# The seam between two sequences of a fused attention and dense kernel: next keys, next chunks and the last outputs in another order

**Trace summary.** The page is one execution under the profiler, slowest core; times in us unless marked ns, Lnnn a source line. Parts: engine busy times, 40 slices in busy tenths (PEclk is TensorE's granted clock), DMA queues, the critical chain, the costliest instruction groups (busy, mean ns, idle before and its releaser), DMA issues.

```text
span 1602.0 us, 21741 instructions; the slowest of 8 cores (1585.2 to 1602.0 us)
## 1 busy us (share of the span) xinstructions
PE 1537.7 (96%) x7360; PEld 712.5 (44%) x7360; DVE 823.6 (51%) x1602; ACT 436.7 (27%) x814; POOL 348.4 (22%) x285
## 2 busy tenths in 40 slices
PE   7999999999999999999976999999999999999995
PEld 3444444444444444445432444444444454444442
DVE  5646545221336576564874454322225656756567
ACT  4553443222112112221343244222211211212121
POOL 0316811510100110111232570350020101101011
PEclk9999999999999999999988999999999999999998
DMA  8998797123433334435788479512252343444441
GB/s 246 235 255 261 225 217 200 45 66 106 129 94 72 85 99 108 93 89 125 157 209 218 119 184 249 145 53 79 79 159 63 84 109 81 92 114 91 92 104 53
DMA packets 226557, 211.66 MB, mean 132 GB/s; under 512 B 176528, under 2 KB 176528, under 8 KB 226448
## 3 DMA queue, kind: packets, MB, share of 16 engines
q1 hardware_dynamic: 198112, 133.19, 35.2%
q10 hardware_dynamic: 19264, 44.05, 8.9%
q0 software_dynamic: 9072, 33.03, 6.5%
HBM read 122.16 MB, written 45.09 MB: 104 GB/s over the span
## 4 chain that ended last, share of the span: by engine, by line
PE 71%; DVE 9%; DMA 6%; ACT 5%; issue 5%; SPq 2%; POOL 1%; ACTq 1%; DVEq 0%; POOLq 0%
PE ps L859 7%; PE ps L861 7%; PE ps L860 7%; PE ps L894 6%; PE ps L882 5%; PE ps L881 5%; PE ps L880 5%; PE ps L819 5%; PE ps L818 5%; PE ps L820 5%; PE ps L840 4%; PE ps L842 4%; PE ps L844 4%; DMA qt<-qn 2%; SPq L498 1%
## 5 line engine op out<-in xcount | busy, mean ns | idle before, releaser
L860 PE MATMUL ps<-kg,qb 128*128 128x512 bf16 (+3 forms) x640 | 219.2, 347 | 0.0
L859 PE MATMUL ps<-kg,qb 128*128 128x512 bf16 (+3 forms) x640 | 219.2, 347 | 0.0
L861 PE MATMUL ps<-kg,qb 128*128 128x512 bf16 (+3 forms) x640 | 218.9, 347 | 0.0
L759 POOL TENSOR_TENSOR yy<-xc,yy 128x1024 f32<-128x1024 f32 x31 | 72.8, 2348 | 669.9 <-ACT yy L1071 669.9
L882 PE MATMUL ps<-v,pt 128*128 128x512 bf16 x544 | 206.2, 379 | 0.0
L881 PE MATMUL ps<-v,pt 128*128 128x512 bf16 x544 | 206.2, 379 | 0.0
L880 PE MATMUL ps<-v,pt 128*128 128x512 bf16 x544 | 206.2, 379 | 0.0
L894 PE MATMUL ps<-wfb,qt 128*128 128x512 bf16 x512 | 124.9, 401 | 41.3 <-DMA qt<-qn 40.8
L950 ACT ACTIVATE stc<-stc,c 128x1 f32<-128x1 f32 x96 | 28.2, 294 | 392.4 <-DVE stc L1301 205.0
L1212 DVE TENSOR_TENSOR kg<-ps,kg 128x512 bf16<-128x512 f32 x64 | 44.0, 689 | 155.5 <-ACT kg L1000 155.4
L1049 ACT ACTIVATE row<-row,stc 128x1024 f32<-128x1024 f32 (+7 forms) x48 | 43.1, 898 | 243.8 <-DVE stc L1279 243.8
(11 more groups left out here) (181 smaller groups left out, 2736.2 us busy)
## 6 DMA issues: line engine op xcount, KB each, us to landing
ring<-wv_s ACTq DMA_DIRECT2D x56, 512.0 KB, 4.6
qb<-q_s SPq DMA_DIRECT2D x32, 512.0 KB, 4.5
xc<-x POOLq DMA_DIRECT2D x31, 512.0 KB, 4.9
out<-yy POOLq DMA_DIRECT2D x31, 512.0 KB, 5.6
ring<-h_s ACTq DMA_DIRECT2D x28, 512.0 KB, 3.6
xin<-x SPq DMA_DIRECT2D x24, 512.0 KB, 5.4
wv_s<-vso SPq DMA_DIRECT2D x4, 1792.0 KB, 10.1
q_s<-ko SPq DMA_DIRECT2D x12, 512.0 KB, 5.9
```

Of the source, the lines that this page charges most:

```text
L859: T.matmul(ps[:, 0:w], qh, kh, start=(j == 0), stop=False)
L860: T.matmul(ps[:, 0:w], qh, kl, start=False, stop=False)
L861: t = T.matmul(ps[:, 0:w], ql, kh, start=False, stop=(j == EC - 1 and k + 1 < len(ws)))
```

**Old kernel.**

| what | value |
|---|---|
| time, median of 3 runs | 1598.78 us (1597.54 to 1599.31) |
| span of the profiled execution, slowest core | 1602.0 us |
| PE (TensorE matmul) busy | 1537.7 us, 96% |
| DVE (VectorE) busy | 823.6 us, 51% |
| ACT (ScalarE) busy | 436.7 us, 27% |
| POOL (GpSimd) busy | 348.4 us, 22% |
| share of the chain of waits: PE | 71% |
| share of the chain of waits: DVE, DMA | 9%, 6% |
| dense matmuls (L894): busy, idle before them | 124.9 us, 41.3 us |

**Task.**

```python
x = L0_attn_x                                    # [16, 2048, 1024] float32
# attention on the normalized input
h = _layernorm(x)
q, k, v = h @ WQ.T, h @ WK.T, h @ WV.T
scores = q @ k.T / 32                            # causal, softmax over the keys
x = x + _layernorm(softmax(mask(scores)) @ v)
# dense layer on the normalized sum, quantized to 8 bits per row
n = _layernorm(x)
n = n * rsqrt(mean(n * n) + 1e-6)
scale = 127 / max(max(abs(n)), 1e-5)
n = clip(round(n * scale), -128, 127) / scale
x = x + _layernorm(n @ (w_int8 * weight_scale).T + bias)
```

**Modification.** On TensorE the keys units 0 and 1 of the second sequence move from behind the dense layer of block 14 to ahead of it; unit 2 stays ahead of the dense layer of block 15. The chunks 0 to 3 of the second sequence are loaded, normalized and transposed one step earlier, and chunks 4 and 5 are transposed in step 15 ahead of the transpose for block 14's dense layer, not behind it. The loads of four `ring` buffers move behind the transpose for block 15's dense layer. VectorE and ScalarE get a written-out end of the sequence: block 13's output is taken inside block 14's arithmetic, block 15's quantized rows come directly behind those of block 14, then keys units 0 and 1, the chunks 6 and 7, block 14's output, keys units 2 and 3, and last block 15's output. One unit more (`N_TAIL + 1`) is so taken out of the second sequence's own loop on those two engines.

```diff
@@ -276,8 +276,8 @@
 
 
 
-    STAT_AT = [{0: 6, 1: 7, 9: 8, 12: 9}, {0: 7, 8: 8, 12: 9}]
-    HIGH_AT = [{0: 6, 2: 7, 10: 8, 13: 9}, {1: 6, 2: 7, 9: 8, 13: 9}]
+    STAT_AT = [{0: 6, 1: 7, 9: 8, 12: 9}, {8: 8, 12: 9}]
+    HIGH_AT = [{0: 6, 2: 7, 10: 8, 13: 9}, {9: 8, 13: 9}]
 
     SPILL_AT = {7: [0, 1], 8: [2, 3], 10: [4, 5], 11: [6, 7]}
 
@@ -323,12 +323,12 @@
                     yield ("AV", s, i, 1), 7 if i % 2 else 3
                 if nxt and i == NCH:
                     yield ("KG", s + 1, 0, 0, 2), 0
+                if nxt and i == NCH - 1:
+                    yield ("KG", s + 1, 0, 0, 0), 0
+                    yield ("KG", s + 1, 0, 0, 1), 0
                 if i >= 1:
                     yield ("FF", s, i - 1, 0), 4
                     yield ("FF", s, i - 1, 1), 5
-                if nxt and i == NCH - 1:
-                    yield ("KG", s + 1, 0, 0, 0), 0
-                    yield ("KG", s + 1, 0, 0, 1), 0
 
     bank, before = {}, {}
     count, last = [0] * 8, {"kg": 3, "sc": 1}
@@ -457,7 +457,7 @@
             if m >= 2:
                 wait_lo(SY, s, m - 2)
             elif s:
-                wait_full(SY, "AV", s - 1, NCH - 4, 1)
+                wait_full(SY, "AV", s - 1, NCH - 5, 1)
             if s and m in (8, 9):
                 wait_full(SY, "SC", s - 1, NCH - 1, len(pieces(NCH - 1)) - 1)
             c = ORD[m]
@@ -488,6 +488,8 @@
             if m >= 8 and (h == 0 if s else m in (9, 11)):
                 x = c if s else m - 9
                 SY.wait_ge(g_t, sums_before(s, 0) + 4 * x + 4)
+            if s and m == 0:
+                wait_full(SY, "AV", s - 1, NCH - 4, 1)
             if m == 8:
                 SY.wait_ge(v_cp, s + 1)
                 wait_spilled(SY, s, 3)
@@ -631,21 +633,26 @@
 
                 if nxt and NCH - 4 <= i < NCH:
                     load_h_up(i - NCH + 4, s + 1)
-                if nxt and i == NCH - 3:
+                if nxt and i == NCH - 4:
                     load_x(s + 1, 0)
                     load_x(s + 1, 1)
+                if nxt and i == NCH - 3:
+                    for m in range(2):
+                        transpose(s + 1, m)
+                        load_x(s + 1, m + 2)
                 if nxt and i == NCH - 2:
-                    transpose(s + 1, 1)
-                    load_x(s + 1, 3)
-                if nxt and i == NCH - 1:
+                    for m in range(2, 4):
+                        transpose(s + 1, m)
+                        load_x(s + 1, m + 2)
                     spill(s + 1, 0)
                     spill(s + 1, 1)
-                    transpose(s + 1, 3)
-                    load_x(s + 1, 5)
+                if nxt and i == NCH - 1:
                     spill(s + 1, 2)
-                if nxt and i == NCH:
-                    for e in range(H_UP, EC):
-                        load_ring(item["KG", s + 1, 0, 0, e])
+                    spill(s + 1, 3)
+                    transpose(s + 1, 4)
+                    load_x(s + 1, 6)
+                    transpose(s + 1, 5)
+                    load_x(s + 1, 7)
                 if n_pieces(i + 1) > 1:
                     if i:
                         transpose_q(s, i - 1)
@@ -655,18 +662,9 @@
                         transpose_p(s, i + 1)
                     if i:
                         transpose_q(s, i - 1)
-                if nxt and i == NCH - 3:
-                    transpose(s + 1, 0)
-                    load_x(s + 1, 2)
-                if nxt and i == NCH - 2:
-                    transpose(s + 1, 2)
-                    load_x(s + 1, 4)
-                if nxt and i == NCH - 1:
-                    transpose(s + 1, 4)
-                    load_x(s + 1, 6)
-                    spill(s + 1, 3)
-                    transpose(s + 1, 5)
-                    load_x(s + 1, 7)
+                if nxt and i == NCH:
+                    for e in range(H_UP, EC):
+                        load_ring(item["KG", s + 1, 0, 0, e])
                     spill(s + 1, 4)
 
         for h in range(2):
@@ -733,6 +731,12 @@
             then(GP.tensor_tensor(t4, b21[:, 0], t2, ALU.subtract))
             GP.tensor_tensor(t4, t4, b21[:, 1], ALU.add).then_inc(g_t, 1)
 
+        def staged_lo(s, m):
+            GP.wait_ge(a_hi, s * NCH + m + 1)
+            t = ln_buf(s, m)
+            GP.tensor_tensor(t[:, :, 1], x_buf(s, m).rearrange("p (h c) -> p h c", h=2),
+                             t[:, :, 0], ALU.subtract).then_inc(g_lo, 1)
+
         def load_xr(s, i):
             GP.dma_start(out=residual(s, i), in_=x_d[s, TAU[i] * 128:(TAU[i] + 1) * 128, :]
                         ).then_inc(xr_in[i % 2], 16)
@@ -755,6 +759,8 @@
                 t = s * NCH + i
                 if t + 1 == NSEQ * NCH:
                     break
+                if s + 1 < NSEQ and i == NCH - 3:
+                    staged_lo(s + 1, 5)
                 GP.wait_ge(a_z, t + 1)
                 GP.tensor_tensor(yy, xc[i % 2], yy, ALU.add).then_inc(g_o, 1)
                 GP.wait_ge(g_o, t + 1)
@@ -766,14 +772,8 @@
                 GP.dma_start(out=out_d[s, TAU[i] * 128:(TAU[i] + 1) * 128, :],
                             in_=yy).then_inc(o_out, 16)
                 if s + 1 < NSEQ:
-                    for c in {NCH - 5: (0, 1), NCH - 4: (2, 3),
-                              NCH - 3: (4, 5)}.get(i, ()):
-
-                        GP.wait_ge(a_hi, (s + 1) * NCH + c + 1)
-                        ln_c = ln_buf(s + 1, c)
-                        GP.tensor_tensor(ln_c[:, :, 1],
-                                        x_buf(s + 1, c).rearrange("p (h c) -> p h c", h=2),
-                                        ln_c[:, :, 0], ALU.subtract).then_inc(g_lo, 1)
+                    for m in {NCH - 6: (0, 1), NCH - 5: (2, 3), NCH - 4: (4,)}.get(i, ()):
+                        staged_lo(s + 1, m)
         SYN = nc.gpsimd
         SYN.wait_ge(o_out, 16 * (NSEQ * NCH - 1))
 
@@ -928,12 +928,12 @@
                         attend(s, i, h)
                 if nxt and i == NCH:
                     keys(s + 1, 0, 0, 2)
+                if nxt and i == NCH - 1:
+                    keys(s + 1, 0, 0, 0)
+                    keys(s + 1, 0, 0, 1)
                 if i >= 1:
                     dense(s, i - 1, 0)
                     dense(s, i - 1, 1)
-                if nxt and i == NCH - 1:
-                    keys(s + 1, 0, 0, 0)
-                    keys(s + 1, 0, 0, 1)
 
 
     def act():
@@ -1111,7 +1111,7 @@
                 norm(0, m)
         for s in range(NSEQ):
             for g in range(2):
-                for h, e in kg_units(g)[N_TAIL if s and not g else 0:]:
+                for h, e in kg_units(g)[N_TAIL + 1 if s and not g else 0:]:
                     kg_step(s, g, h, e)
                 for k in range(7):
                     for c in range(4):
@@ -1121,7 +1121,7 @@
                         if g == 0 and k in CHUNK_UNDER and c == 1:
                             norm(s, CHUNK_UNDER[k])
             nxt = s + 1 < NSEQ
-            for i in range(-1, NCH + 2 if nxt else NCH - 1):
+            for i in range(-1, NCH - 1):
                 K = n_pieces(i + 1)
                 if 0 <= i - 1 < NCH:
                     stat_1(s, i - 1)
@@ -1135,21 +1135,27 @@
                     stat_3(s, i - 1)
                 if K > 1:
                     probabilities(s, i + 1)
-                if nxt and i == NCH - 3:
-                    norm(s + 1, 0)
+                if nxt and i in (NCH - 4, NCH - 3):
+                    norm(s + 1, 2 * (i - NCH + 4))
+                    norm(s + 1, 2 * (i - NCH + 4) + 1)
                 if nxt and i == NCH - 2:
-                    norm(s + 1, 2)
-                if nxt and i == NCH:
-                    kg_step(s + 1, 0, 0, 0)
-                if nxt and i in (NCH - 3, NCH - 2):
-                    norm(s + 1, 1 + 2 * (i - NCH + 3))
-                if nxt and i == NCH - 1:
                     norm(s + 1, 4)
-                    norm(s + 1, 5)
-                if nxt and i == NCH:
-                    kg_step(s + 1, 0, 0, 1)
-                    kg_step(s + 1, 0, 0, 2)
-            if not nxt:
+            if nxt:
+                stat_1(s, NCH - 2)
+                norm(s + 1, 5)
+                finish(s, NCH - 3)
+                stat_3(s, NCH - 2)
+                stat_1(s, NCH - 1)
+                stat_3(s, NCH - 1)
+                kg_step(s + 1, 0, 0, 0)
+                kg_step(s + 1, 0, 0, 1)
+                norm(s + 1, 6)
+                norm(s + 1, 7)
+                finish(s, NCH - 2)
+                kg_step(s + 1, 0, 0, 2)
+                kg_step(s + 1, 0, 0, 3)
+                finish(s, NCH - 1)
+            else:
                 stat_1(s, NCH - 2)
                 stat_3(s, NCH - 2)
                 stat_4(s, NCH - 3)
@@ -1448,21 +1454,38 @@
                     for k in range(1, K):
                         score_out(s, i + 1, k)
                     row_max(s, i + 1)
-                    if nxt and i in (NCH - 3, NCH - 2):
```

(40 more changed lines are left out.)

**Outcome.** The kernel now needs 1.1% less time.

The changed kernel took 1583.67 us (median), the kernel before 1599.05 us beside it; the ratio is 0.9888, with a 95% interval of 0.9855 to 0.9922.

A forecast was written before the change was run, and what follows sets the result against it. TensorE was taken as bound by two dense-input waits ending the first sequence, at most 25.4 us recoverable with slower matmuls. 1598.8 - 17 + 1 for earlier staging gave about 1582 us, range 1573 to 1593.

The forecast's parts named there:

- Two keys units fill the wait before block 14: TensorE, end of first sequence: two units of 5.2 us each fill the 8.22 us wait, which goes whole.
- The two waits as separate terms of a sum: Before blocks 14 and 15: the 8.22 us wait goes whole, the 12.69 us wait shrinks to 6 us.
- Block 15's rows: VectorE, end of first sequence: 15.6 us of work, started right behind block 14's rows, ends at about 839 to 841.
- The landing of block 15's transpose: SyncE queue: takes 6.5 to 9 us, not 16; block 15's dense layer starts near 847, with 6 us idle left.
- The ring loads "among the traffic": SyncE queue: block 15's transpose waited 16 us behind other traffic, ring loads among it, which now come later.
- 0 to 3 us of cost before block 13's dense layer: Earlier staging may cost this ahead of that layer, which already waits 1.22 us; 1 us entered the sum.
- The total of 17 us: Gain on the path from block 15's dense layer starting near 847, not 863.7.
- The rival: One queue: transposes of chunks 2 to 5 delay last steps some 5 us each, about 1605 us; chance of slower 0.04.

**Why the prediction was right.**

The prediction said 1582 us (1573 to 1593), faster, by 17 us. Measured: 1583.67 us against 1599.05, ratio 0.9888 (0.9855 to 0.9922). The main cause of the outcome is that TensorE no longer stands idle for the transposed inputs of the last two dense layers of the first sequence. On the slowest core those waits, ahead of the layers of blocks 14 and 15, were 8.22 and 12.69 us before and are 0.00 and 0.45 us after, and the matmuls behind them run in 3.6 us, not 5.9. Putting single parts back shows which part carries which wait.

- **Two keys units fill the wait before block 14: right.** That layer was said to start with no wait and to run at full speed, and it did. With the units alone put back behind it, the changed kernel waits 7.9 to 9.0 us there and wins little (ratio 0.9958).
- **The two waits as separate terms of a sum: right only because the whole change was made.** The units alone, put into the kernel before, gave 0.9989 (0.9977 to 1.0002): the idle time moved to block 15, which then waited 10.9 to 14.6 us.
- **Block 15's rows, said to be ready at 839 to 841 us: met at 840.84, by luck.** Everything lies 5.7 us later on the measured core than on the one that the forecast was read from, as the last attention ended at 827.1 and not at 821.4 us. Counted from there, block 14's rows came after 2.5 us, as forecast (1.6 to 3.6), but block 15's after 13.7 us and not after 17.6 to 19.6. The forecast had VectorE take 15.6 us for them, as in the kernel before; it took 11.3 us, as three steps that had stood beside GpSimd's and ScalarE's work on chunks no longer did (their rows are in the last section). In the kernel before the rows ended 24.1 us after the last attention. With chunks 6 and 7 put ahead of them in the changed kernel they ended 20.5 to 22.5 us after it, and block 15 waited 5.0 to 7.1 us again.
- **The landing of block 15's transpose, taken as 6.5 to 9 us with 6 us of idle time left: the second term that was mis-sized.** It took 3.0 us on the slowest core, with the DMA engines idle ahead of it (share 0.00 from 834 to 841 us). The forecast so had block 15's dense layer start 25.6 us after the last attention; it started after 19.4 us, and the three keys units and block 14's layer alone take 19.2 us. The idle time left is 0.45 us there and at most 2.1 us on any core, and what it waits for is a PSUM bank that VectorE frees, not the transpose.
- **The ring loads "among the traffic" that slowed it: right for the kernel before, wrong for the changed one.** Moved behind in the kernel before, alone, they are worth the whole second wait (ratio 0.9957; 0.0 to 1.4 us of wait left). Moved back ahead in the changed kernel they cost nothing (0.9899 against 0.9888), since the copies of chunks 4 and 5 are now through the queue early and the loads are too.
- **0 to 3 us of cost before block 13's dense layer, of which 1 us went into the sum: about 1 us, one layer earlier.** Block 13's layer waited 1.2 to 1.9 us before and 1.0 to 2.4 us after. Block 12's waited 0.0 to 0.7 us before and 0.9 to 1.7 us after, and its average is 1.1 to 1.3 us in each of the four kernels with the earlier staging, against 0.1 to 0.3 us in the four without it.
- **The total of 17 us, taken from the slowest core: right by luck, as two errors cancel.** That core, number 3, gained 24.3 us from the start of block 13's dense layer to the end of block 15's (62.2 to 37.9 us), 7 more than forecast, since the forecast left 6 us of idle time and perhaps slow matmuls behind it. But its second wait, 12.69 us, was the longest of the eight; six cores had 5.7 to 6.7 us, and won about 17 us. Which core ends last changes from execution to execution, and block 13's layer began anywhere from 797.9 to 810.1 us over the cores of the kernel before, so the kernel's time moved by what most cores won.

The rival, that transposes of the chunks ahead of others in one queue would delay the last steps and give about 1605 us, did not come: the queue's early copies fell into time in which nothing that TensorE wanted was behind them. The 1 us ahead of block 12's layer is not that either: its transpose took 6.1 us to land on core 1 in both kernels, and was issued later.

The units and the ring loads moved in the kernel before, without the rest, still leave the stretch from block 13's layer to the end of block 15's at 48.5 to 50.0 us, where the whole change makes it 37.6 to 40.4. These last 10 us fall into two parts. From the start of block 13's layer to that of block 14's it takes 29.3 us on average without the rest, 24.6 us with the whole change and 24.3 us with the whole change and block 15's rows late. So some 5 us lie ahead of block 14's layer and not with the late rows; 2.8 to 3.8 us of them are a keys unit's wait for chunk 3's transpose, which the earlier staging takes away. The rest lies behind block 14's layer, where late rows alone cost about 6.5 us. No kernel left out the earlier staging alone, so its share is argued from these waits and not shown.

**What to carry to other kernels.**

When an engine waits twice in a row for results of the same chain, filling the first wait alone moves it into the second: here the two units alone gave a ratio of 0.9989, and together with an earlier second result they were worth the difference between 0.9958 and 0.9888. Read the chain of the last wait back to the engine that makes the data and to what stands ahead of it in the DMA queue, and look at the same wait on every core before it is priced from the slowest one. The worth of a single reordering depends on the others: four loads moved behind a transpose were worth 7 us in one order of the queue and nothing in another.

**What the hardware showed that was not expected.**

A DMA transpose of 128x1024 bfloat16 from SBUF to SBUF (block 15's) landed 3.0 to 3.1 us after its issue on all cores when the DMA engines had been idle. It took 4.2 to 6.4 us in the kernel before with the four ring loads moved behind it; on core 1, with 5.3 us, the DMA share was 1.20 in the 4 us before its issue. Right behind these four loads of 512 KB it took 8.5 to 9.2 us on six cores, 13.4 and 16.0 us on the other two; why these two differ is open. Its instruction held the SyncE queue for 1.2 us, 1.3 to 1.8 us and 3.7 to 7.6 us in the three cases. Block 14's, in the kernel before at a DMA share of 1.03, held it for 2.07 us, so the share alone doesn't set this.

Some VectorE instructions took several times their usual length, each beside a GpSimd `TENSOR_TENSOR`. VectorE of the changed kernel (0.74 us for the same line 13 us later):

```profile
822.84 2.61 DVE L1341 TENSOR_SCALAR dd<-xc,stc 128x1024 f32<-128x1024 f32 x1
...
836.08 0.74 DVE L1341 TENSOR_SCALAR dd<-xc,stc 128x1024 f32<-128x1024 f32 x1
```

GpSimd of the changed kernel:

```profile
822.55 2.35 POOL L765 TENSOR_TENSOR yy<-xc,yy 128x1024 f32<-128x1024 f32 x1 [4.18 <-ACT yy L1071]
```

The VectorE instruction ends at 825.45, 0.55 us after GpSimd's at 824.90: it looks as if it had stood still until then. The Trainium skill, page "SBUF — State Buffer", section "SBUF: two separate sides", says that the two engines share a pair of ports as an exclusive lock held for the whole instruction, and that the other one blocks, where the VectorE instruction is in a two-port mode or has two SBUF inputs. By that rule, the trace agrees: 2.61 us beside GpSimd, 0.74 us alone. These 1.9 us lie in block 14's rows, behind which 3.1 us were free (landing at 829.74 + 4.5 = 834.2, dense layer at 837.30).

The same happened to two short instructions in the kernel before, in the arithmetic for block 15's rows. VectorE there:

```profile
831.90 2.12 DVE L1301 SCALAR_TENSOR_TENSOR stc<-stc 128x1 f32<-128x1 f32 x1
835.73 1.69 DVE L1309 TENSOR_TENSOR stc<-stc 128x1 f32<-128x1 f32 x1 [1.71 <-ACT stc L953]
```

GpSimd there:

```profile
831.88 2.12 POOL L774 TENSOR_TENSOR v<-v 128x1024 bf16<-128x1024 f32 x1
835.27 2.13 POOL L774 TENSOR_TENSOR v<-v 128x1024 bf16<-128x1024 f32 x1 [1.27 <-ACT v L969]
```

The same two of the changed kernel, where GpSimd has no arithmetic at that time:

```profile
831.57 0.22 DVE L1307 SCALAR_TENSOR_TENSOR stc<-stc 128x1 f32<-128x1 f32 x1
832.57 0.16 DVE L1315 TENSOR_TENSOR stc<-stc 128x1 f32<-128x1 f32 x1 [0.79 <-ACT stc L953]
```

That is 1.9 and 1.5 us, and 0.9 us more of waiting for ScalarE, which normalized a chunk in between. Together they are the 4.3 us by which block 15's rows took VectorE less in the changed kernel.

In the kernel before the granted clock was 0.61 on average over the wait for block 15's input and 0.64 in the 6 us behind it, and 16 matmuls took 5.89 us in place of 3.6. In the changed kernel the same followed two much shorter idle times: 2.44 us ahead of block 13's dense layer on core 1 (granted clock 0.72 from 811 to 817 us) and 2.14 us ahead of block 15's on core 6 (0.76 from 836 to 843 us); each of these layers took 5.3 us. Behind 2.26 us of idle time on core 6 block 13's layer still ran in 3.62 us, so the length of the idle time alone didn't decide it. The Trainium skill, page "TensorE: Matmul & The Clock Gate", section "What's actually happening", gives 1.2 GHz for an idle array and 2.4 GHz for a busy one; the trace agrees in kind: the granted clock is 1.00 where TensorE was busy and lower around the waits, and the longest of these matmuls took 634 ns where the median took 379 ns in the kernel before.
